# Second cross attention: keys spread by VectorE, values placed last, shifts sooner, transposes tile by tile; expert scatters one turn sooner

### Which function is being tuned?

```python
def cross(q, k, v, Wq, bq, Wk, bk, Wv, bv, Wo, bo):        # 16 heads of 16
    query, key_, value = heads(q @ Wq + bq), heads(k @ Wk + bk), heads(v @ Wv + bv)
    attn = softmax(einsum('bhqd,bhkd->bhqk', query, key_) / sqrt(16))
    return merge(einsum('bhqk,bhkd->bhqd', attn, value)) @ Wo + bo

x = x + cross0(layernorm(x), ctx, ctx, mask, ...)          # first cross attention
x = x + ffn0(layernorm(x), ...)                            # self attention, top-2 router, 8 experts
x = x + cross1(layernorm(x), ctx, ctx, ...)                # second cross attention
x = x + ffn1(layernorm(x), ...)                            # experts take their top tokens, scatter-add
```

### Which lines change?

In the second cross attention the 16 instructions that spread the keys move from ScalarE to VectorE, which does eight after the shift of step 2 and eight after the moments of step 3. The 8 that place the values move from step 3 to the end, behind the four maxima of chunk 0. The shifts of chunks 2 and 3 are made ahead of the additions and moments of their steps, and not behind them. In both cross attentions TensorE waits for each tile of 128 normalised rows before its transposes, and not for all four of a chunk. In the experts each turn scatters the tile of three turns ago, and not that of four, and three tiles instead of four are left for after the loop. Nothing that is computed changes.

```diff
--- before.py
+++ after.py
@@ -208,6 +208,14 @@
                     nc.vector.tensor_tensor(kbias[:], bc(bqk[:, 1], 2, [P, HALVES, HH]), bc(headmask[:], 1, [P, HALVES, HH]),
                                             ALU.mult).then_inc(kbias_made, 1)
 
+                def place_keys(half):
+                    dve.wait_ge(kbias_made, 1)
+                    dve.wait_ge(k_psum, half + 1)
+                    for h in range(HH):
+                        nc.vector.tensor_scalar(kblk[:, :, half, h], rows[:, half, 0:B * SC].rearrange("p (b k) -> p b k", b=B),
+                                                headmask[:, h:h + 1], kbias[:, half, h:h + 1], ALU.mult,
+                                                ALU.add).then_inc(kblk_made, 1)
+
                 def place_fill():
                     if masked:
                         nc.vector.tensor_copy(identb[:], ident[:]).then_inc(identb_made, 1)
@@ -306,17 +314,20 @@
 
                 if not masked:
                     for step in range(CHUNKS + 2):
+                        if 3 <= step < 5:
+                            make_x_shift(step - 1)
                         if step < CHUNKS:
                             add_experts(step)
                             moments(step)
-                        if 1 <= step <= CHUNKS:
+                        if 1 <= step <= CHUNKS and not 3 <= step < 5:
                             make_x_shift(step - 1)
                         if step == 1:
                             place_key_bias()
-                        if step == 3:
-                            place_values()
+                        if 2 <= step < 4:
+                            place_keys(step - 2)
                         if step >= 6:
                             maximum(0, step - 6)
+                    place_values()
                 else:
                     moments(0)
                     dve.wait_ge(k_["made"], CONSTANTS)
@@ -468,12 +479,6 @@
 
                 if not masked:
                     for step in range(CHUNKS + 3):
-                        if step == 3:
-                            act.wait_ge(kbias_made, 1)
-                        if 3 <= step < 5:
-                            act.wait_ge(k_psum, step - 2)
-                            for h in range(HH):
-                                place_keys(step - 3, h)
                         if 2 <= step < CHUNKS + 2:
                             evacuate_xnT(step - 2)
                         if 1 <= step < CHUNKS + 1:
@@ -515,10 +520,10 @@
             @block.tensor
             def _(pe):
                 def transpose_xn(c):
-                    pe.wait_ge(xn_ready, CT * (c + 1))
                     if c >= 1:
                         pe.wait_ge(xnT_ready, c)
                     for t in range(CT):
+                        pe.wait_ge(xn_ready, CT * c + t + 1)
                         for half in range(HALVES):
                             last = nc.tensor.transpose(front[:, half, t * P:(t + 1) * P],
                                                        xn[:, c % 2, t, half * P:(half + 1) * P], ident[:])
@@ -2025,8 +2030,8 @@
                     if k + 2 < MT:
                         add_b2(k + 2, turn + (j + 2) // U, (j + 2) % U)
                     make_rstd(k)
-                    if k >= 4:
-                        scatter(k - 4)
+                    if k >= 3:
+                        scatter(k - 3)
 
                 def scatter(k):
 
@@ -2043,7 +2048,7 @@
                 add_b2(1, 0, 1)
                 turns(pool, body)
                 make_rstd(MT)
-                for k in range(MT - 4, MT):
+                for k in range(MT - 3, MT):
                     scatter(k)
```

### Where does the old version spend its time?

The page is one execution under the profiler, slowest core; times in us unless marked ns, Lnnn a source line. Parts: engine busy times, 40 slices in busy tenths (PEclk is TensorE's granted clock), DMA queues, the critical chain, the costliest instruction groups (busy, mean ns, idle before and its releaser), DMA issues. The chain is left out here.

```text
span 1886.0 us, 29295 instructions
## 1 busy us (share of the span) xinstructions
PE 1684.5 (89%) x10228; PEld 791.4 (42%) x10228; DVE 1245.4 (66%) x2177; ACT 976.8 (52%) x1825; POOL 574.0 (30%) x645
## 2 busy tenths in 40 slices
PE   7899799799999999999999797599958997629997
PEld 4566464222222222222222266376634664215555
DVE  7444358888888888888886088588854554681222
ACT  4333245488888888888888532255546332302221
POOL 5200063242321112211112135367755000113433
PEclk9999999899999999999999898799979999759999
DMA  5000059733222222222200252412130000532543
GB/s 151 1 1 1 21 169 293 247 63 58 42 41 41 41 42 41 41 41 48 55 20 2 99 183 72 116 57 66 52 112 1 1 2 1 181 116 55 138 111 34
DMA packets 112865, 134.71 MB, mean 71 GB/s; under 512 B 18672, under 2 KB 88688, under 8 KB 112464
## 3 DMA queue, kind: packets, MB, share of 16 engines
q1 hardware_dynamic: 102016, 114.33, 22.3%
q0 software_dynamic: 9552, 17.97, 4.0%
q10 hardware_dynamic: 1152, 0.54, 0.1%
HBM read 78.60 MB, written 54.06 MB: 70 GB/s over the span
## 5 line engine op out<-in xcount | busy, mean ns | idle before, releaser
L1027 DVE TENSOR_REDUCE sa_mhalf<-sa_a 128x2 f32<-128x1024 f32 x512 | 604.1, 1220 | 83.9 <-PE sa_a L1239 82.0
L1172 ACT ACTIVATE sa_e<-sa_b 128x512 f32<-128x512 f32 x683 | 383.5, 601 | 76.3 <-PE sa_b L1272 76.2
L1282 PE MATMUL sa_b2o<-sa_e,sa_v 128*17 128x512 f32 x2048 | 269.5, 598 | 0.0
L1172 ACT ACTIVATE sa_e<-sa_b2o 128x512 f32<-128x512 f32 x341 | 205.0, 601 | 40.4 <-PE sa_b2o L1272 40.4
L1272 PE MATMUL sa_b<-sa_q,sa_k 112*128 112x512 bf16 x468 | 162.9, 387 | 2.8 <-ACT sa_e L1172 2.7
L975 POOL TENSOR_TENSOR sa_rden<-sa_o_rows,sa_minus_one 128x16 f32<-128x16 f32 x32 | 93.1, 2909 | 178.2 <-ACT sa_o_rows L1155 178.2
L250 DVE TENSOR_REDUCE xa_mx<-xa_rows 128x16 f32<-128x1024 f32 x64 | 78.3, 1223 | 87.3 <-PE xa_rows L557 87.1
L1239 PE MATMUL sa_a<-sa_k,sa_q 48*128 48x512 bf16 x704 | 113.1, 388 | 13.3 <-DVE sa_mhalf L1027 13.2
L964 POOL CAST sa_negm<-sa_neg 16x128 bf16<-16x128 f32 x32 | 9.3, 292 | 347.8 <-issue 338.8
L442 ACT ACTIVATE xa_pT<-xa_cols 128x1024 f32<-128x1024 f32 x64 | 62.1, 1022 | 81.6 <-PE xa_cols L589 81.6
L1272 PEld LDWEIGHTS sa_b<-sa_q,sa_k 112*128 112x128 bf16 x468 | 40.6, 97 | 150.9 <-ACT sa_e L1172 130.0
(11 more groups left out here) (353 smaller groups left out, 2978.7 us busy)
## 6 DMA issues: line engine op xcount, KB each, us to landing
k_parts<-sa_parts SPq DMA_DIRECT2D x96, 128.0 KB, 2.2
tc_w<-in_L_ffn_W SPq DMA_DIRECT2D x24, 512.0 KB, 8.3
sa_q<-q_parts SPq DMA_DIRECT2D x44, 192.0 KB, 5.4
sa_k<-k_parts SPq DMA_DIRECT2D x44, 192.0 KB, 5.7
q_parts<-sa_parts SPq DMA_DIRECT2D x16, 384.0 KB, 3.4
ex_xg<-expert_in SPq DMA_DIRECT2D x39, 132.0 KB, 2.1
v_groups<-sp_vt SPq DMA_DIRECT2D x8, 544.0 KB, 4.6
sa_v<-v_groups SPq DMA_DIRECT2D x16, 272.0 KB, 7.3
```

The costliest lines, as they stand in the source:

```text
L1027: nc.vector.tensor_reduce(mhalf[a % 2][:, half, head:head + PAIRED + 1:PAIRED, t], aps[a_slot(use)][:], axis=X, op=ALU.max).then_inc(a_use ...
L1172: nc.scalar.activation(ex[(KT * n + kt) % (LAG + 1)][:, head], bps[use % 3], ACT.Exp, scale=SCALE).then_inc(b_used, 1)
L1282: last = nc.tensor.matmul(ops[32 * head:32 * head + VW], vs[s][:, kt, head], ex[(KT * n + kt) % (LAG + 1)][:, head], start=(kt == 0), stop ...
```

### What were the times without the change?

| | |
|---|---|
| median of 3 runs | 1886.1 us (1883.17 to 1886.42) |
| the profiled execution's own time | 1887.72 us |
| its span in the trace | 1886.0 us |
| mean granted TensorE clock | 0.948 |
| TensorE matmul busy | 1684.5 us (89%) |
| VectorE busy | 1245.4 us (66%) |
| ScalarE busy | 976.8 us (52%) |
| GpSimd busy | 574.0 us (30%) |

### Faster or slower?

Change in run time: -0.33%.

The changed kernel takes 1878.85 us (median of 8 runs, 1877.04 to 1881.30) against 1885.82 us (median of 8 runs, 1883.17 to 1887.67) for the kernel before. The ratio is 0.9967, with a 95% interval of 0.9958 to 0.9976: faster by 7.0 us, 0.33%. The forecast was 1878.1 us; some of its steps are off in size all the same, and in part they cancel.

The account below looks back on a forecast made before the run. ScalarE's work in order was taken to starve TensorE at the second cross attention's start, with TensorE the limit from chunk 3 on. Terms 5.8 + 1.2 + 1.0 = 8.0 us gave 1878.1 us, range 1874.5 to 1882.5.

Parts of the forecast that it names:

- the 5 to 7.5 us that were forecast: Second cross attention: VectorE's time for the 16 key placings, 0.3 to 0.5 us each, falling into its idle time.
- 4.5 us of that stage: Start of second cross attention: 7.5 us of key placings off ScalarE, less about 3 us that buy nothing.
- 3 us back as hidden: Second cross attention: about 3 of the 7.5 us lie behind TensorE's projection of queries and buy nothing.
- The term for the transposes tile by tile: Second cross attention: transposing each row tile once ready gives back some 1.3 us of the 3 us hidden.
- 5.8 us: Whole term for the start of the second cross attention: 7.5 - 3 + 1.3, about 5.8 us.
- The sooner shifts: Second cross attention: the two sooner shifts keep the key placings on VectorE out of ScalarE's way; no separate size.
- Placing the values last: Second cross attention: adds some 2.5 us on VectorE behind the fourth maximum, with 4.9 us free: no cost.
- The way to slower that was feared: Second cross attention: GpSimd's 18.55 us of additions stretch the value placings, leaving 1889 us; held unlikely, chance of slower 0.03.
- The scatters: End of the experts' loop: three scatters instead of four left behind it, 1.2 us gained before the reload of rows.
- In the first cross attention the forecast was 1.0 us: First cross attention: overlapping TensorE's 2.06 us wait for VectorE's rows with 1.74 us of transposes gives some 1.0 us.

Follow-up runs that it names:

- last waits filled: The changed kernel with five more matmuls in TensorE's waits in the last chunk of the second cross attention: 1876.56 us, ratio 0.9956 to the kernel before.

### Why was the prediction right, and which of its steps were not?

**The main cause.** The gain comes from taking the 16 key placings, 7.5 us, off ScalarE at the start of the second cross attention. There ScalarE normalises each chunk, copies its transposed rows and copies its queries, without a gap, and TensorE waited 3.02 us for it before the transposes of chunk 3. VectorE needs as long for the keys (7.4 us, at the upper end of the 5 to 7.5 us that were forecast), but it does them in time in which it had waited 8.0 us for ScalarE. The stretch from the first key projection to the first score matmul fell from 37.43 to 30.38 us, by 7.05 us. With the keys put back on ScalarE and all else kept it was 35.48 us, so 5.10 us of the 7.05 us hang on them. The kernel before with only the keys moved, the values last and the two shifts sooner had 32.84 us, 4.59 us less than before.

**The forecast gave the keys 4.5 us of that stage, and it met that number by luck.** It took 7.5 us off ScalarE and put 3 us back as hidden behind TensorE's projection of queries. With only the keys moved, the values last and the two shifts sooner the stretch fell by 4.59 us. But the transposes of chunk 3 started only 2.87 us sooner in it (28.43 us behind the first key projection, and 31.30 us before), so about 4.6 us of the 7.5 us were hidden and not 3. The rest is the clock's: the projection of queries behind these transposes took 3.60 us and not 5.29 us. In the three kernels in which TensorE had waited 1.95 to 3.02 us ahead of these transposes it took 4.78, 5.29 and 5.37 us, and in the five in which it had waited 0.92 us or not at all 3.60 to 3.67 us. The forecast had no term for these 1.7 us.

**The term for the transposes tile by tile, 1.3 us in that stage, was too small.** That is what one chunk gives (ScalarE's wait for the transposes, ahead of the copy of chunk 0's rows, fell from 2.06 to 0.78 us), and two chunks gain. By itself on the kernel before, waiting for each tile started the first projection of queries 2.64 us sooner and shortened the stretch by 2.45 us. Taken out of the changed kernel it started that projection 2.96 us later and cost 1.47 us of the stretch. Between these two lies the clock again: that projection took 5.64 us in the changed kernel and 4.16 us with the term taken out. Over all eight kernels it took 5.64, 5.42, 5.05, 4.23 and 4.13 us with the sooner start and 5.39, 5.23 and 4.16 us without, so its length doesn't follow the start. So the stage gave 7.05 us and not 5.8 us: 4.59 us with the keys' part and 2.45 us with the tile by tile waits, each measured on the kernel before.

**The sooner shifts were rightly seen as a condition.** With the keys on VectorE and the shifts of chunks 2 and 3 behind the additions and moments, ScalarE waited 2.14 and 2.51 us for them and 2.46 us of the stretch were lost.

**Placing the values last is free, as forecast.** They are done 4.1 us before the last queries. The way to slower that was feared, that GpSimd's 18.5 us of additions would stretch them, did not come: 2.52 us among the additions, 2.53 us without. The 1889 us that it was given also left the additions where they had stood; they began 10.05 us sooner in the changed kernel, at 1426.00. The Trainium skill, in VectorE: DVE Perf Modes, section Why PSUM operands drop a tier, says that the doubled rate needs both SBUF read ports and that a PSUM operand keeps an fp32 operation to the plain rate. No run here shows these rates. What the trace shows is that the placings, which read PSUM, kept their length among the additions, and that a copy from SBUF to SBUF grew from 0.23 to 1.55 us among them.

**The scatters gave what was forecast.** With three scatters left behind the experts' loop and not four, the time from the last normalised tile to the last scatter is 2.71 us and not 3.98 us, 1.27 us less, against a forecast of 1.2 us.

**In the first cross attention the forecast was 1.0 us, and the new waits gave about 0.7 us.** The forecast overlapped a wait of 2.06 us for VectorE's rows with 1.74 us of transposes. The trace after shows a lead of 2.14 us at the first transpose of the maxima, and most of it is not the change's: with all four tiles waited for again that transpose came at 65.54, against 65.16 with the change and 67.30 before. Two things move it from one trace to the next. One is the load of x: ahead of chunk 3's normalising VectorE waited for rows from DRAM until 22.20 to 23.53 us, and in all eight traces the transpose that waits for the chunk's last tile started 6.50 or 6.51 us behind that. The other is the clock: the projection behind takes 3.60 us at full clock and 4.7 to 5.3 us where the clock is half for part of it. Counted from that transpose, and with the projection at full clock, the maxima came 36.11, 36.11 and 36.12 us later with the new waits and 36.83 us later in both kernels without them, 0.71 us less. The three traces with the slower projection say the same: 37.03 and 37.08 us with the new waits, 37.79 us without. No run shows whether these 0.7 us last to the end of the kernel.

**What the prediction left out is the clock behind the stage.** In the trace of the changed kernel the lead at the first score was 10.70 us and held to 0.01 us over seven chunks. Then the last output projection took 6.73 us at the half clock, where it had taken 3.72 us: 3.01 us given back. A small projection behind it took 2.40 us instead of 3.04 us, 0.64 us won; and the first eight matmuls of the last experts took 6.47 us instead of 5.05 us, 1.42 us lost, again at the half clock for longer. That leaves 6.97 us. So 7.05 + 1.27 us of the change, and 2.38 us of a lead from the parts ahead, less about 3.7 us by the clock behind, give the 7.0 us that the profiled executions differ by. Of the 2.38 us at most 0.7 us are the new waits of the first cross attention, and the rest is chance: the kernel before with only the keys moved, the values last and the shifts sooner, in which nothing ahead is changed, led by 3.03 us at the same place. That the forecast of 1878.1 us came within 0.8 us of the median is in part luck: a stage that gave 1.2 us more and a clock that took some back lie on opposite sides.

The Trainium skill, in TensorE: Matmul & The Clock Gate, section What's actually happening, says that the half clock is the resting state and that activity lifts it, and that the monitor's rhythm is not tied to the kernel's start. By that rule one code can meet the fall before or after a given matmul, and the trace agrees: seven kernels with identical waits and work at that place had 3.72, 3.72, 3.72, 3.72, 5.39, 5.41 and 6.73 us for the same projection.

**The times, at equal clock, lie nearer to the stretches.** In medians the keys' place looks worth only 2.7 us (1881.5 us with them back on ScalarE, 1878.85 us in the changed kernel). Each execution has its mean granted clock, and executions of one kernel differ by 1.43 us for each 0.001 of it (a line through all 95 executions, each kernel about its own mean). Brought to a clock of 0.949 on that line, the mean times are

| kernel | mean at 0.949 | against the changed kernel | stretch, against the changed kernel |
|---|---|---|---|
| before | 1885.7 | +6.5 | +7.05 |
| changed | 1879.2 | | |
| changed, keys back on ScalarE | 1883.7 | +4.5 | +5.10 |
| changed, four tiles before the transposes | 1880.8 | +1.6 | +1.47 |
| changed, shifts behind the moments | 1881.9 | +2.6 | +2.46 |
| before, transposes tile by tile alone | 1884.5 | +5.3 | +4.60 |
| before, keys moved, values last, shifts sooner | 1881.2 | +2.0 | +2.46 |
| changed, last waits filled | 1878.8 | -0.4 | -0.91 |

The stretch holds neither the scatters, 1.27 us, which count for the three kernels that start from the one before, nor anything of other stages. With them the stretches ask for +8.3, +5.9 and +3.7 us there, 0.6 to 1.8 us more than the times give. The clock is given to 0.001 only, the executions scatter by 1.0 us about the line, and each stretch is that of one execution, so no row is good to better than 1 us. The line also takes out what a kernel does to the clock itself, as in the 1.7 us above, so the table is good for the order of the parts and less for their sizes. Where those up to 1.8 us go stays open. That the keys are a large part of the gain is shown by the times too: with them back on ScalarE the median was 2.7 us higher, and moved in the kernel before, with the values last and the two shifts sooner, they made it faster by 1.7 to 4.9 us (95% interval). Their 5.10 us are the stretch's and not the time's.

### What carries over to other kernels?

When two engines can do a job equally fast, move it to the one with idle time even though it is no quicker, and look at once at what else that engine owes the first: here the shifts had to move ahead of the placings or a third of the gain in the stretch was gone. A wait of TensorE can cost more than its length: without the 3.02 us of idle time the projection behind was 1.69 us shorter as well. To weigh parts of a few us, read a stretch between two instructions in each trace, count from the last thing that the change can't touch (here the load of x), and look at the granted clock beside each time; what medians said and what times at equal clock said differed here by up to 1.8 us.

### What did the runs show of the hardware?

- The granted clock of TensorE fell from 2.4 to 1.2 GHz in a chunk in which TensorE had been busy for 3.8 to 4.2 us of each 5 us ahead of the fall and never idle for more than 1.31 us at a time, in three of seven kernels with the same code there, and cost up to 3.01 us in one projection.
- Behind a wait of 1.95 to 3.02 us, eight matmuls of 512 columns in fp32 took 4.78 to 5.37 us in three kernels; behind none, or one of 0.92 us, the same eight took 3.60 to 3.67 us in five.
- Mean granted clock and time of the kernel before, over 39 executions: 0.948, 1888.0 us (9); 0.949, 1885.5 us (22); 0.950, 1883.6 us (7). So 4.4 us between executions of one program on one core go with its clock.
- Spreading 128 x 256 fp32 from PSUM to SBUF with a scalar for each partition takes the two engines the same: eight in 3.71 us on VectorE and in 3.73 us on ScalarE, one every 0.46 to 0.47 us.
